# Sweeping one row block of a two-layer graph kernel as two halves of 512 rows

## What was changed

Row block 1 is swept as two halves of 512 rows. Its part of the matrix is laid out anew on the host: a load, still 1 MiB, holds 512 rows by 512 columns. The first half's sum is turned and its features are made while the second half is swept; block 0's kept uses of the first half's columns, and half of block 1's uses of its own chunks (as a `pair`, the loads of both halves together), then come in the sweep of the second half. The other two kept uses of block 0 and the other half of block 1's own come in sweep 2, as before. Block 1 takes its first four chunks with `half_both`, 16 products for both layers, in place of `direct` and `sums`. In block 1, one layer-one use stands between the sum's copy and its turn (as also after block 0), elsewhere still two; the fill ahead of the kept uses is 5 uses in sweeps 1 and 2 and 6 in later ones, in place of 7. Layer two of block 1 takes its later chunks as pairs. The order of the rest stays, and the number of loads too.

```diff
-TURN_LAG = 2
-FIRST_FILL = 7
+COPY_LAG, TURN_LAG = 1, 2
+COPY_FILL, FIRST_FILL = 5, 6
+HALF_FILL = 4
+HALVED = 1
+HALF_BANKS, HALF_KEPT = (AGAIN, 0), 1
+WEIGHTS = {"use": 1, "half": 1, "half_both": 2, "pair": 2, "end": 0}
...
-            return others[:per_block] + mine + others[per_block:]
+            return others[:per_block // 2] + mine + others[per_block // 2:]
...
-        wait_uses.append(TURN_LAG)
+        wait_uses.append(COPY_LAG if layer == 1 and b <= HALVED else TURN_LAG)
...
+    def seconds(t, bank, cs):
+
+        if t == HALVED:
+            return [("pair", bank, t, c // 2) for c in cs if c % 2 == 0]
+        return [("use", 2, bank, t, c) for c in cs]
...
+    def halved(b):
+
+        wide = per_block // 2
+        half = lambda j, c: ("half", HALF_BANKS[j], b, c, j)
+        both = lambda j: [("half_both", HALF_BANKS[j], HALF_KEPT, b, c, j) for c in range(b * wide)]
+        far = range((b + 2) * wide, blocks * wide)
+        next_one = range((b + 1) * wide, (b + 2) * wide)
+        own = range(b * wide, (b + 1) * wide)
+        fill = [half(0, c) for c in far]
+        fill_with(take(fill, COPY_FILL))
+        for kept in seconds(b - 1, KEPT, chunks(b - 1)):
+            fill_with([kept, *take(fill, 1)])
+        fill_with(fill + both(0) + [half(0, c) for c in (*next_one, *own[::-1])])
+        end(1, HALF_BANKS[0], b, False, 0)
+        fill = [half(1, c) for c in far]
+        fill_with([half(1, next_one[-1])] + both(1) + take(fill, HALF_FILL))
+        new = own[:len(own) // 2]
+        for kept in seconds(b - 1, KEPT, chunks(b)[:per_block // 2]):
+            fill_with([kept, *take(fill, 1)])
+        for c in new:
+            fill_with([half(1, c), ("pair", HALF_KEPT, b, c)])
+        steps.append(("keep", HALF_KEPT, b))
+        fill_with(fill + [half(1, c) for c in (*next_one[:-1], *own[len(own) // 2:])])
+        end(1, HALF_BANKS[1], b, False, 1)
+
     for b in range(blocks):
+        if b == HALVED:
+            halved(b)
+            continue
         fill = fill_of(b)
         if b:
-            fill_with(take(fill, FIRST_FILL))
+            fill_with(take(fill, COPY_FILL if b - 1 == HALVED else FIRST_FILL))
             if b > 1:
-                for c in chunks(b - 1):
-                    step("use", 2, KEPT, b - 2, c)
+                old = chunks(b - 1)
+                for use in seconds(b - 2, KEPT, old[per_block // 2:] if b - 1 == HALVED else old):
+                    step(*use)
                 end(2, KEPT, b - 2, False)
                 fill_with(take(fill, SECOND_FILL))
-            kept = [("use", 2, KEPT, b - 1, c) for c in chunks(b - 1)]
+            old = chunks(b - 1)
+            kept = seconds(b - 1, KEPT, old[per_block // 2:] if b - 1 == HALVED else old)
...
+            def half_use(bank, s, c, first, last):
+
+                for k in range(2 * CHUNK_TILES):
+                    for h in range(2):
+                        mm = product(bank, 2 * (k % 2) + h,
+                                     y[:, 2 * CHUNK_TILES * c + k, quarter(h)], tile_of(s, k),
+                                     first and k < 2, last and k >= 2)
+                return mm
+
+            def half_both(bank, two, s, c, j):
+
+                for k in range(2 * CHUNK_TILES):
+                    for h in range(2):
+                        product(bank, 2 * (1 - j) + h, y[:, 2 * CHUNK_TILES * c + k, quarter(h)],
+                                tile_of(s, k), False, False)
+                    for h in range(2):
+                        mm = product(two, 2 * j + h, z[:, 2 * CHUNK_TILES * c + k, quarter(h)],
+                                     tile_of(s, k), c == 0 and k == 0, False)
+                return mm
+
+            def pair(bank, slots_of, c, first, last):
+
+                for k in range(2 * CHUNK_TILES):
+                    for j, s in enumerate(slots_of):
+                        for h in range(2):
+                            mm = product(bank, 2 * j + h,
+                                         z[:, 2 * CHUNK_TILES * c + k, quarter(h)], tile_of(s, k),
+                                         first and k == 0, last and k == 2 * CHUNK_TILES - 1)
                 return mm
...
+                if j is not None:
+                    for q in range(HT):
+                        mm = pe.matmul(tiles_ps[:, q, :], agg_sb[:, q * P:(q + 1) * P], from_agg[:],
+                                       start=True, stop=True)
+                    mm.then_inc(halves_turned, 2)
+                    return
```

More of the change, by code:

```diff
@@ L67 @@
 D_BANK, E_BANK = (7, 1), (0, 2)
+HALVED = 1
+HALF_BANKS, HALF_KEPT = (AGAIN, 0), 1
+STREAMS = ("use", "half", "half_both", "pair", "direct", "sums")
+WEIGHTS = {"use": 1, "half": 1, "half_both": 2, "pair": 2, "end": 0}
 P1, P2, P4 = (0, 2), (1, 3), ((2, 3), (0, 1))
@@ L104, in turn, with end @@
             steps.append(("turn", *turning.pop()))
-    def end(layer, bank, b, final=False):
+    def end(layer, bank, b, final=False, j=None):
         if layer == 2 and not final and b < KEPT_BLOCKS:
@@ L110, in end @@
         turn()
-        steps.append(("end", layer, bank, b, final))
-        turning.append((layer, b, final))
-        wait_uses.append(TURN_LAG)
+        steps.append(("end", layer, bank, b, final, j))
+        turning.append((layer, b, final, j))
+        wait_uses.append(COPY_LAG if layer == 1 and b <= HALVED else TURN_LAG)
     def step(*what):
+        if wait_uses and wait_uses[0] <= 0:
+            turn()
         if wait_uses:
-            wait_uses[0] -= 1
-            if wait_uses[0] < 0:
-                turn()
+            wait_uses[0] -= WEIGHTS.get(what[0], 1)
         steps.append(what)
@@ L127, in fill_with @@
                 step(*use)
+    def seconds(t, bank, cs):
+        if t == HALVED:
+            return [("pair", bank, t, c // 2) for c in cs if c % 2 == 0]
+        return [("use", 2, bank, t, c) for c in cs]
     def again(t, js, bank, final=False):
-        return [*(("use", 2, bank, t, c) for j in js for c in chunks(j)),
+        return [*(use for j in js for use in seconds(t, bank, chunks(j))),
                 ("end", 2, bank, t, final)]
@@ L134, in take @@
         taken = []
-        while fill and (n or fill[0][0] == "end"):
-            n -= fill[0][0] == "use"
+        while fill and (n > 0 or fill[0][0] == "end"):
+            n -= WEIGHTS[fill[0][0]]
             taken.append(fill.pop(0))
         return taken
+    def halved(b):
[21 more added lines that the diff above has]
+        end(1, HALF_BANKS[1], b, False, 1)
     for b in range(blocks):
+        if b == HALVED:
+            halved(b)
+            continue
         fill = fill_of(b)
         if b:
-            fill_with(take(fill, FIRST_FILL))
+            fill_with(take(fill, COPY_FILL if b - 1 == HALVED else FIRST_FILL))
             if b > 1:
-                for c in chunks(b - 1):
-                    step("use", 2, KEPT, b - 2, c)
+                old = chunks(b - 1)
+                for use in seconds(b - 2, KEPT, old[per_block // 2:] if b - 1 == HALVED else old):
+                    step(*use)
                 end(2, KEPT, b - 2, False)
                 fill_with(take(fill, SECOND_FILL))
-            kept = [("use", 2, KEPT, b - 1, c) for c in chunks(b - 1)]
+            old = chunks(b - 1)
+            kept = seconds(b - 1, KEPT, old[per_block // 2:] if b - 1 == HALVED else old)
             first = [take(fill, 1) for _ in kept]
@@ L152, in make_plan @@
         batches = b * per_block // BATCH
-        left = sum(use[0] == "use" for use in fill) - (LAST_FILL if b == last else 0)
+        left = sum(WEIGHTS[use[0]] for use in fill) - (LAST_FILL if b == last else 0)
         for n in range(batches):
@@ L171, in make_plan @@
     for b in (last - 1, last):
-        for c in chunks(last):
-            step("use", 2, KEPT, b, c)
+        fill_with(seconds(b, KEPT, chunks(last)))
         end(2, KEPT, b, True)
@@ L189, in chunks_of @@
         return [(step[3], step[4])]
+    if step[0] in ("half", "half_both"):
+        b, c, j = step[-3:]
+        return [(b, 2 * c + j)]
+    if step[0] == "pair":
+        return [(step[2], 2 * step[3] + j) for j in range(2)]
     return [(step[1], step[2] * BATCH + u) for u in range(BATCH)]
 def has_batches(end_step):
-    _, layer, bank, b, _ = end_step
-    return b > 0 and (layer == 1 or bank == KEPT) or layer == 2 and b < KEPT_BLOCKS
+    _, layer, bank, b, _, j = end_step
+    return b > 0 and j is None and (layer == 1 or bank == KEPT) or layer == 2 and b < KEPT_BLOCKS
 def place_loads(streams, per_block):
@@ L204, in name @@
         b, c = chunk
-        return b, c, step[0] == "use" and step[1] == 2 and c // per_block >= b + 2
+        second = step[0] == "use" and step[1] == 2 or step[0] == "pair"
+        return b, c, second and c // per_block >= b + 2
     uses = {}
@@ L235, in place_banks @@
     for step in plan:
-        if step[0] == "use":
-            bank = step[2]
```

(142 more changed lines are left out.)

## The computation

```python
def reference(x, adj, W0, W1):            # x 8192 x 64, adj 8192 x 8192, float32
    x = layernorm(x + (adj @ x) @ W0)
    a = adj + eye(8192)
    deg = a.sum(axis=1)
    dinv = where(deg > 0, deg ** -0.5, 0)
    x = layernorm(x + ((dinv[:, None] * a * dinv[None, :]) @ x) @ W1)
    return x
```

## Where the time went without the edit

| | |
|---|---|
| median of 3 runs | 909.95 us (909.77 to 910.47) |
| profiled execution, time / span | 909.63 us / 907.9 us |
| TensorE (PE) busy | 878.9 us, 97% of the span, 7984 matmul records |
| VectorE (DVE) busy | 514.3 us, 57% |
| DMA queue of the matrix | 358.86 MB, 95.9% of 16 engines' span |
| granted TensorE clock, mean | 0.996 of full speed |

### Profiler output for the unedited kernel

The page is one execution under the profiler, slowest core; times in us unless marked ns, Lnnn a source line. Parts: engine busy times, 40 slices in busy tenths (PEclk is TensorE's granted clock), DMA queues, the critical chain, the costliest instruction groups (busy, mean ns, idle before and its releaser), DMA issues.

```text
span 907.9 us, 17502 instructions
## 1 busy us (share of the span) xinstructions
PE 878.9 (97%) x7984; PEld 277.7 (31%) x7984; DVE 514.3 (57%) x868; ACT 43.4 (5%) x100; POOL 0.2 (0%) x4
## 2 busy tenths in 40 slices
PE   7998799899999999999999999999999999999996
PEld 4332233223333333333333323333333333323332
DVE  2100431546365764756657867587865877763564
ACT  2100101000100010000100010000010000010111
POOL 0000000000000000000000000000000000000000
PEclk9999999999999999999999999999999999999999
DMA  9999999999999998999899996999969999999994
GB/s 380 422 421 421 421 420 421 421 421 421 420 422 419 419 421 354 420 421 420 361 417 419 418 392 271 422 419 403 378 281 411 420 421 401 388 421 421 420 422 164
DMA packets 50617, 362.07 MB, mean 399 GB/s; under 512 B 5616, under 2 KB 5744, under 8 KB 6768
## 3 DMA queue, kind: packets, MB, share of 16 engines
q1 hardware_dynamic: 49392, 358.86, 95.9%
q10 hardware_dynamic: 1152, 2.10, 0.6%
HBM read 358.84 MB, written 2.10 MB: 398 GB/s over the span
## 4 chain that ended last, share of the span: by engine, by line
PE 88%; DMA 11%; DVE 1%; issue 1%; ACT 0%; DVEq 0%
PE banks_ps L441 84%; DMA slots<-adj_chunks 10%; PE banks_ps L432 3%; PE banks_ps L511 1%; PE banks_ps L505 1%; DMA work<-params 0%; DVE work L784 0%; DVE work L776 0%; DVE agg_sb L827 0%; DVE g L799 0%; PE banks_ps L417 0%; PE banks_ps L411 0%; DVE work L670 0%; DVE work L674 0%; DVE sums L794 0%
## 5 line engine op out<-in xcount | busy, mean ns | idle before, releaser
L441 PE MATMUL banks_ps<-slots,yz 128*32 128x512 f32 x5952 | 707.1, 593 | 16.1 <-DMA slots<-adj_chunks 11.6
L441 PEld LDWEIGHTS banks_ps<-slots,yz 128*32 128x32 f32 x5952 | 207.1, 110 | 424.3 <-issue 388.7
L441 PE MATMUL banks_ps<-slots,mixes 128*32 128x512 f32 x1792 | 252.2, 594 | 0.0
L711 DVE TENSOR_TENSOR slots<-slots 128x1024 f32<-128x1024 f32 x56 | 68.6, 1225 | 116.8 <-PE banks_ps L441 116.8
L441 PEld LDWEIGHTS banks_ps<-slots,mixes 128*32 128x32 f32 x1792 | 71.8, 110 | 168.0 <-issue 164.8
L716 DVE TENSOR_TENSOR slots<-slots 128x1024 f32<-128x1024 f32 x56 | 68.6, 1225 | 1.9
L714 DVE TENSOR_TENSOR slots<-slots 128x1024 f32<-128x1024 f32 x56 | 68.6, 1225 | 1.9
L729 DVE TENSOR_TENSOR agg_sb<-agg_sb,banks_ps 32x512 f32<-32x512 f32 x56 | 38.4, 686 | 53.9 <-ACT held L603 52.3
L712 DVE TENSOR_TENSOR slots<-slots 128x1024 f32<-128x1024 f32 x56 | 68.2, 1217 | 0.0
L745 DVE TENSOR_TENSOR g<-banks_ps,g 128x512 f32<-128x512 f32 x8 | 5.5, 692 | 93.1 <-PE banks_ps L511 93.1
L729 DVE TENSOR_TENSOR held<-held,banks_ps 32x512 f32<-32x512 f32 x56 | 38.3, 684 | 1.8
(11 more groups left out here) (63 smaller groups left out, 160.6 us busy)
## 6 DMA issues: line engine op xcount, KB each, us to landing
slots<-adj_chunks SPq DMA_DIRECT2D x340, 1024.0 KB, 12.9
slots<-xT_parts SPq DMA_DIRECT2D x2, 1024.0 KB, 5.8
out<-g ACTq DMA_DIRECT2D x8, 256.0 KB, 7.4
work<-params SPq DMA_DIRECT2D x1, 224.0 KB, 2.5
```

The costliest lines, as they stand in the source:

```text
L441: return pe.matmul(banks_ps[quarter(q), bank, :], stationary, moving, start=first, stop=last)
L711: v.tensor_tensor(a22, a21, a22, ALU.add).then_inc(quads_summed, 1)
```

## Forecast, written ahead of the run

TensorE and loads were taken to limit the kernel alternately, with the start of sweep 3 as the next bound. Its lead of about 1.3 us was the whole gain, giving 908.6 us, range 906.0 to 910.6.

## On the chip

The kernel needs nearly the same time, 0.16% more.

| | before | changed |
|---|---|---|
| median of 22 runs each | 909.87 us (909.60 to 910.83) | 910.85 us (910.53 to 912.58) |
| ratio, 95% interval | | 1.0016 [1.0010, 1.0021] |
| profiled execution, time / span | 909.63 / 907.9 us | 911.32 / 909.5 us |

The kernel became slower by 1.0 us, 0.16%. The changed kernel's executions lie in two groups, 13 at 910.5 to 911.3 us (median 910.68) and 9 at 912.3 to 912.6 us (median 912.46), and the profiled one is the longest of the first group.

The account below looks back on a forecast made before the run.

Parts of the forecast that it names:

- The 7 us of work moved into sweep 1 don't come back, because sweep 2 becomes bound by its loads: Four uses, 7.0 us, leave sweep 2 for sweep 1; sweep 2 falls to about 75 us of work, bound by loads.
- The gain is the lead of sweep 3's sixth chunk, about 1.3 us; that chunk lands at 265.1 us: At sweep 3's start the sixth chunk lands at 265.1 us, before used at 266.35 us: gain about 1.3 us.
- The gain comes from work moved by the halves: Two uses each of block 0 and block 1, 7.0 us in all, move from sweep 2 into sweep 1.
- What follows is TensorE-bound as before: Past the start of sweep 3, TensorE is the limit as in the kernel before; no further gain is counted.
- The slower side: features late behind a shorter fill in sweeps 3 to 7: TensorE waits for features, a slip costing 1 us in each of sweeps 3 to 7: about 913.6 us; slower 0.15.

## Review

### Why the prediction was right ahead of sweep 7 and wrong for the whole

The prediction named 908.6 us (906.0 to 910.6). The main cause of the measured outcome is a wait that it didn't have. The changed kernel took 910.85 us against 909.87 us because TensorE stood still for 2.04 us near the end of sweep 7, waiting for VectorE to finish the combination of the partial sums in a PSUM bank that the next use takes over. In the kernel before nine uses stood between the end of the sums and that use, and covered the combination; in the changed one seven did. With two more uses put back there, and nothing else changed, the kernel took 908.44 us, 1.4 us faster than before; with two uses taken away there in the kernel before, which has no halves, TensorE waited 2.04 us in the same place and the median of five executions was 913.64 us (912.08 to 915.26).

Point by point:

- *The 7 us of work moved into sweep 1 don't come back, because sweep 2 becomes bound by its loads.* Right, and shown: with 21 loads of sweep 2 halved, the changed kernel (with the nine uses put back) fell from 908.44 to 902.07 us, while the kernel before stayed at 909.91 us with the same lighter loads. TensorE was busy for 47.88 of 50 us from 200 us on in the changed kernel with DMA at 421 GB/s, and for all 50 with the loads halved. The Trainium skill, Perfetto Trace Analysis, section Roofline, in its note that HBM use above 100% is normal for single-core trn2 kernels, says that one core is bounded by its 16 DMA engines at about 435 GB/s together; the trace agrees in kind, with a DMA share of 1.01 at 420 to 421 GB/s in both kernels.
- *The gain is the lead of sweep 3's sixth chunk, about 1.3 us; that chunk lands at 265.1 us.* Right: in the changed kernel with the nine uses put back TensorE waited for that chunk until 265.03 us, and the gain was 1.4 us. With seven uses at the head of the sweep in place of six, the seventh chunk set the bound (267.46 us) and the gain was 0.6 us, which is not clear of the spread.
- *The gain comes from work moved by the halves.* The prediction took this for granted, and it isn't so. With block 1 swept whole and only the fills and the turn's lag changed, the kernel took 908.59 us: two fewer uses at the pace of the loads at the head of sweep 2 already bring TensorE up to the bound in sweep 3. The size came out right because that bound caps the gain of any edit that uses up the lead, and not because the moved work was needed for it.
- *What follows is TensorE-bound as before.* This step failed. The plan after sweep 3 was taken to be the same work in the same order; but block 1's later uses come as pairs of weight 2, the dealing-out of sweep 7's fill hands out a whole pair where one unit is due, and two uses slid from behind the combination to ahead of it. The combination ran from 804.95 us until the next use could start at 818.94 us; TensorE's seven uses began at 804.29 us and were over at 816.90 us. Two more, 3.5 us, cover it. The diff showed the weights; behind the head of sweep 3 the prediction asked only whether features come late, and had nothing in its sum for the combination, without a reason. The description of the change, that the order of the rest stays, was not exact either: in sweep 7 it didn't.
- *The slower side: features late behind a shorter fill in sweeps 3 to 7.* Not what happened: the changed kernel's chain runs over TensorE without a gap from 265.70 to 804.93 us, and from the turn of sweep 3 to that of sweep 6 it takes 335.13 us, before 335.12 us.

So the measured time is 909.87 us less a gain of 1.4 us, which the prediction had, plus a loss of 2.4 us, which it had not. Both are differences to the 908.44 us of the run with the nine uses put back, so their sum comes out by itself; what supports the second on its own is the chain, in which the way from the turn of sweep 6 to that of sweep 7 grew by 2.24 us, and the 13 shorter executions, whose median of 910.68 us lies 2.24 us above 908.44 us.

What stays open is why nine of the changed kernel's 22 executions took 1.8 us more than the others. With the two uses put back none of 11 did (908.25 to 909.25 us), so it seems to hang on the wait. The mean granted clock of a whole execution averages 0.9959 in the nine and 0.9978 in the thirteen; 0.0019 of 910 us is 1.7 us, an estimate of the size of the gap, so a stretch at a lower clock fits. But in the kernel before this mean goes from 0.993 to 0.998 without the time following, and none of the nine was profiled: where such a stretch lies, and that the wait brings it about, is not shown.

### What to carry to other kernels

Where two limits alternate, work moved ahead is worth at most the smallest lead that the other limit still has at any later point: list those leads (when a chunk lands against when it is used) before pricing the move, and look for a cheaper edit that uses up the same lead; here three constants of the plan did it, two for the fills and one for the turn's lag.
A pacing rule that counts in units must be looked at again when an item of two units appears: read the final order of steps at every place where a fixed number of uses covers another engine's latency, also far from the change.

### What the runs showed of the hardware

In the kernel before, TensorE stood idle for 3.08 us until 111.77 us, and its granted clock then fell to half, 1.2 of 2.4 GHz. The use behind that wait, and two windows (clock, DMA share and GB/s are the last three columns):

```profile
111.77 2.64 PE L441 MATMUL banks_ps<-slots,yz 128*32 128x512 f32 x16 [3.08 <-issue]
112.00:114.00 2.00, 2.00 (x16) 0.58 (x12) 0.00 (x0) 0.00 (x0) 0.00 (x0) 0.71 1.00 418
114.00:116.00 2.00, 2.00 (x16) 0.72 (x12) 0.00 (x0) 0.00 (x0) 0.00 (x0) 0.50 1.04 426
```

The clock fell in the same way in the three other profiled kernels that sweep block 1 whole, each with an idle time of 3.1 us there, and stayed at 1.00 from 108 to 116 us in the four with halves, where TensorE was busy. The Trainium skill, TensorE: Matmul & The Clock Gate, in the section What's actually happening, says that the throttled clock is the default and that activity releases it; the trace agrees in direction. The fall cost nothing at the end, since the loads are the limit there: TensorE's wait for sweep 2's fifth chunk ended at 182.84 us with the fall (the kernel before with the shorter fills alone) and at 182.88 us without it (the changed kernel with the nine uses put back), with a DMA share of 1.01 from 120 to 182 us in both. The 2.04 us of idle time from 816.90 us in the changed kernel's profiled execution were not followed by such a fall: the granted clock is 1.00 from 818 to 890 us.
